# Graph attention block on one core: node products behind the scores, score columns by TensorE, the prologue in another order

## The chip, the cores and the metric

One core of a Trainium2 chip. A time is the device time of one execution in microseconds. TensorE (PE) multiplies matrices into PSUM banks, ScalarE (ACT), VectorE (DVE) and GpSimd (POOL) work elementwise, SyncE (SP) issues the DMAs. Each engine runs its own instructions in the order in which they are written, and waits on semaphores for the others.

## What is computed

The reference, cut to what matters:

```python
h = relu(layernorm(x))                                   # x: 2048 x 512
seq = (h @ W_seq).reshape(2048, 16, 32)                  # 16 heads of 32
s1 = einsum('nhd,d->hn', seq, a1); s2 = einsum('nhd,d->hn', seq, a2)
scores = leaky_relu(s1[:, :, None] + s2[:, None, :], 0.2) + (1 - adj) * -65500
hidden = einsum('hij,jhd->ihd', softmax(scores), seq).reshape(2048, 512)
x = x + elu(hidden @ W_out + b_out)
h = relu(layernorm(x))
# quantised layer: act_quant(h) @ weight_quant(w), relu, act_quant, then adj @ (...)
x = x + layer2(h, adj)
```

## The kernel before, in words

The 2048 nodes are 16 tiles of 128. **Prologue.** One loop of 20 steps (A_STEPS) on every engine; a step t works on different tiles at once. VectorE takes the statistics of tile t+1 (L675, L679), GpSimd makes scale and shift of them (L358 to L367), ScalarE writes relu of the normalised tile as f16 and as f32 (L482, L483), GpSimd subtracts to get the low f16 part (L416), TensorE turns both parts (L1064, eight transposes), VectorE copies them into hT (L755). From hT come the **node products** (L1080, 12 products of 512 columns, seq = h @ W_seq, taken out by seq_out, L737) and the **score products** (L1029, 12 products of 32 columns, taken out at L760). The columns of the score product are W_seq times a1 and a2 for each head: times_a1 on VectorE and value_product on GpSimd multiply, score_columns sums (L652), split_score_columns makes two f16 parts. The largest absolute weight is found first (weights_peak, weights_scale), since it scales the f16 split of W_seq.

In the same loop the adjacency matrix comes in: 16 row groups of 1 MB through three buffers, cast by ScalarE at the steps in CAST (L495), corrected by pairs for empty rows (fix_empty, L718), turned by TensorE (transpose_pair, L1047), and copied into adjT by ScalarE (transposed_low, L458) and VectorE (transposed_high, L723). The turned s1 scores go to memory in four parts (L1055, L501, L281) and come back as rows that are broadcast over the partitions (first_row, L285).

**Heads.** For each head and each group g of four key tiles, mask rows of 2048 queries (for head 0 two halves of 1024) say where s1 + s2 is positive. ScalarE makes ACT_OF[g] of the four rows (first_rows L472, act_rows L522), VectorE the others (own_rows, L685), then VectorE joins the group with the adjacency (L694: first_half, second_half, head_group) and TensorE may use it (attend, L1102 and L1105, 512 products per head). The values of a head are made in values_product, values_high (L530) and values_low (L881). A head's results lie in all eight banks, and VectorE evacuates them in four pairs (L847) between the masks of the next head; the next head's first products on a pair wait for that. Three engines share the mask work by the table ACT_OF and the program's written order; there is no scheduler.

After the 16 heads come the output projection, the second layer and the final products (L1140) with adjT.

## Time and profile before

| | us |
|---|---|
| median of 3 runs | 633.25 (633.06 to 633.49) |
| the profiled execution | 631.44 |
| its span in the trace | 629.6 |

| engine | busy us | share |
|---|---|---|
| TensorE, products | 562.5 | 89% |
| VectorE | 514.1 | 82% |
| ScalarE | 493.2 | 78% |
| GpSimd | 103.5 | 16% |

The span is cut by hand into the prologue (to the first head product at 106 us), the heads (to 487 us), and the rest. A busy share tells little by itself: the question in each stretch is which engine the others wait for there.

### The profile page before, as it was taken

How to read it: one execution, taken by the hardware profiler on the slowest of the kernel's cores; microseconds unless marked ns; L12 is line 12 of the kernel's file. 1: busy time of each engine (PE TensorE's matmuls, PEld its weight loads, DVE VectorE, ACT ScalarE, POOL GpSimd, SP SyncE). 2: the span in 40 equal slices, each digit the busy share in tenths (PEclk: the TensorE clock that was granted, in tenths of full speed). 3: DMA queues.
4: the chain of work that ended last, by engine and by line, in shares of the span. 5: the costliest groups of instructions: out<-in, count | busy, mean ns of one | idle time of the engine just before them, and what ended most of it. 6: DMA issues, size and time to landing. Idle time of an engine off the chain costs nothing.

```text
span 629.6 us, 21187 instructions
## 1 busy us (share of the span) xinstructions
PE 562.5 (89%) x9546; PEld 469.1 (75%) x9546; DVE 514.1 (82%) x644; ACT 493.2 (78%) x388; POOL 103.5 (16%) x180
## 2 busy tenths in 40 slices
PE   1589873866999999999999999999999889999997
PEld 0356543766999999999999999999999444444443
DVE  4888578479999999999999999999984689994321
ACT  4579787799999999999999999999940568885000
POOL 4655510000200000000010050000000364541000
PEclk9999985898999999999999999999999989999999
DMA  6868643321012021212012112101025000000312
GB/s 241 301 241 273 220 171 104 85 69 65 6 70 70 4 70 30 108 70 70 2 70 70 36 36 70 70 3 70 4 72 200 1 1 2 1 1 2 118 67 84
DMA packets 17786, 51.09 MB, mean 81 GB/s; under 512 B 5408, under 2 KB 5664, under 8 KB 13728
## 3 DMA queue, kind: packets, MB, share of 16 engines
q1 hardware_dynamic: 17696, 49.73, 22.6%
q8 instruction: 76, 1.25, 0.8%
q14 instruction: 14, 0.11, 0.1%
HBM read 45.39 MB, written 4.33 MB: 79 GB/s over the span
## 4 chain that ended last, share of the span: by engine, by line
PE 61%; DVE 20%; ACT 7%; issue 7%; DMA 2%; POOL 2%; SPq 1%; DVEq 0%; ACTq 0%; POOLq 0%
PE banks L1102 30%; PE banks L1105 16%; PE banks L1140 9%; ACT region L522 4%; DVE region L694 4%; PE banks L1080 3%; DVE region L685 2%; DVE vstore L1004 2%; DVE region L972 1%; DVE lnst L974 1%; DVE region L984 1%; DMA comb<-in_L_gnn_a 1%; DVE sums L847 1%; DMA s1row<-s_rows 1%; PE banks L1064 1%
## 5 line engine op out<-in xcount | busy, mean ns | idle before, releaser
L522 ACT ACTIVATE region<-s1row,tmps 128x2048 fp8e4<-128x2048 f32 (+1 forms) x176 | 325.6, 1936 | 0.0
L1102 PE MATMUL banks<-vstore,region 128*128 128x132 f16 x2560 | 228.5, 221 | 11.2 <-DVE sums L847 11.2
L1102 PEld LDWEIGHTS banks<-vstore,region 128*128 128x128 fp8e4 x2560 | 227.1, 96 | 11.7 <-issue 11.7
L1105 PE MATMUL banks<-vstore,adjT 128*128 128x66 f16 x2560 | 228.3, 192 | 0.0
L1105 PEld LDWEIGHTS banks<-vstore,adjT 128*128 128x128 fp8e4 x2560 | 226.9, 98 | 0.0
L694 DVE TENSOR_TENSOR region<-region,adjT 128x2048 uint32<-128x2048 uint32 (+1 forms) x68 | 146.7, 2157 | 9.6 <-ACT region L522 9.6
L1102 PE MATMUL banks<-vwork,region 128*128 128x132 f16 x1536 | 140.6, 223 | 10.1 <-issue 9.1
L1102 PEld LDWEIGHTS banks<-vwork,region 128*128 128x128 fp8e4 x1536 | 138.6, 98 | 10.2 <-issue 10.2
L1105 PE MATMUL banks<-vwork,adjT 128*128 128x66 f16 x1536 | 140.3, 194 | 3.2 <-issue 3.2
L1105 PEld LDWEIGHTS banks<-vwork,adjT 128*128 128x128 fp8e4 x1536 | 137.8, 99 | 3.7 <-issue 3.5
L685 DVE TENSOR_SCALAR region<-s1row,tmpn 128x2048 uint8<-128x2048 f32 (+1 forms) x88 | 102.9, 1188 | 2.0 <-DMA s1row<-s_rows 1.8
L847 DVE TENSOR_REDUCE sums<-banks 128x264 f32<-128x528 f32 x64 | 43.5, 700 | 18.0 <-PE banks L1105 18.0
L1140 PE MATMUL banks<-region,adjT 128*128 128x512 f16 x256 | 56.1, 379 | 0.0
L1080 PE MATMUL banks<-region,vwork 128*128 128x512 f16 x192 | 47.9, 403 | 0.0
L1140 PEld LDWEIGHTS banks<-region,adjT 128*128 128x128 fp8e4 x256 | 25.0, 98 | 30.2
L1191 PE MATMUL banks<-wout,region 128*128 128x512 f16 x192 | 45.3, 387 | 0.0
L1009 DVE SCALAR_TENSOR_TENSOR s1row<-banks,fscale,region 128x512 f32<-128x512 f32 x16 | 11.7, 748 | 35.1 <-PE banks L1140 35.1
L437 POOL TENSOR_TENSOR vstore<-seqh,vstore 128x512 f16<-128x512 f32 x16 | 18.6, 1165 | 124.5 <-ACT vstore L565 124.5
L1191 PEld LDWEIGHTS banks<-wout,region 128*128 128x128 f16 x192 | 18.9, 100 | 22.5 <-issue 1.7
L1080 PEld LDWEIGHTS banks<-region,vwork 128*128 128x128 f16 x192 | 18.7, 102 | 21.3 <-issue 4.3
L495 ACT ACTIVATE region<-region 128x2048 uint8<-128x2048 f32 x16 | 30.4, 1899 | 0.0
L565 ACT ACTIVATE vstore<-seqh 128x512 f16<-128x512 f32 x16 | 9.8, 621 | 25.9 <-DVE seqh L867 25.9
(151 smaller groups left out, 577.3 us busy)
## 6 DMA issues: line engine op xcount, KB each, us to landing
region<-in_adj SPq DMA_DIRECT2D x16, 1024.0 KB, 6.4
s1row<-s_rows SPq DMA_DIRECT2D x15, 1024.0 KB, 5.7
region<-in_x SPq DMA_DIRECT2D x16, 256.0 KB, 4.1
region<-in_x SPq DMA_DIRECT2D x4, 1024.0 KB, 10.1
out_x<-s1row SPq DMA_DIRECT2D x16, 256.0 KB, 2.0
seqh<-in_L_gnn_W_seq SPq DMA_DIRECT2D x2, 512.0 KB, 4.6
s1row<-s_rows SPq DMA_DIRECT2D x2, 512.0 KB, 5.4
vstore<-in_L_gnn_W_out SPq DMA_DIRECT2D x1, 1024.0 KB, 9.2
```

Source lines behind the costliest of these rows:

```text
L437: pool.tensor_tensor(hid16[:, t % 2, 1], seqh[:, t].rearrange("p h d -> p (h d)"), hid16[:, t % 2, 0], ALU.subtract).then_inc(hid_low, 1)
L495: act.activation(adjb8[:, v // 2 % 2, :, v % 2], adjf[:, v % AB, :], ACT.Copy, scale=float(MONE8), accum_out=deg[:, v:v + 1]).then_inc(adj ...
L522: act.activation(masks[:, h % 2 * UG + g, jt, a:b], s1row[:, h % 2, a:b], ACT.Sigmoid, bias=tmps[:, g * JG + jt, h:h + 1], scale=SHARP, sa ...
L685: dve.tensor_scalar(masks8[:, h % 2 * UG + g, jt, a:b], s1row[:, h % 2, a:b], tmpn[:, key, h:h + 1], float(ONE8), ALU.is_ge, ALU.mult).the ...
L694: dve.tensor_tensor(masksw[:, slot, :, words], masksw[:, slot, :, words], adjTw[:, keys, words], ALU.bitwise_and).then_inc(masks_ready, 1)
L847: dve.tensor_reduce(sums[:, h % 2, 2 * QB * pair:2 * QB * (pair + 1)].rearrange("p (b t) a c -> p b (t a) c", b=2), parts, AX_X, ALU.add). ...
L1004: dve.tensor_scalar(us[:, u % 2, :], us[:, u % 2, :], ACT_LEVELS, MAGIC, ALU.min, ALU.add).then_inc(us_up, 1)
L1080: ins = pe.matmul(bank[2 + u % 2], hT[:, u % HB, a, c, :], wseq16[:, c, b, :], start=c == 0 and n == 0, stop=c == KC - 1 and n == 2)
L1102: pe.matmul(bank[b][:, q * HC:(q + 1) * HC], masks[:, head % 2 * UG + g, jt, tile], vparts[head % 3][:, key, :], start=key == 0 and q == 0 ...
L1105: ins = pe.matmul(bank[b][:, q * HC + HC // 2:(q + 1) * HC], adjT8[:, key, tile], vparts[head % 3][:, key, HC // 2:HC], start=False, stop= ...
L1140: ins = pe.matmul(bank[t % 8], adjT8[:, jt, t * P:(t + 1) * P], supq[:, jt, :], start=jt == 0, stop=jt == NT - 1)
L1191: ins = pe.matmul(bank[2 + u % 2], hidT[:, u % 2, a, c, :], wout16[:, c, b, :], start=c == 0 and n == 0, stop=c == KC - 1 and n == 2)
```

## The change

All edits are in the prologue and in heads 0 and 1:

- The score columns come from TensorE: W_seq is turned (16 f32 transposes, copied to wT by ScalarE) and multiplied with bdiag, which holds a1 and a2 block by block and is filled by eight small DMAs; VectorE's and GpSimd's products and sums with a1 and a2 are gone.
- The start is in another order: tile 1 is loaded ahead of the second half of W_seq, VectorE makes the high part of one half of W_seq, and tile 0 is turned while the scale is being found.
- In each step of the loop node products of an older tile (SEQ_STEPS, three or four back) come first, then the turning of the newest, then its predecessor's scores (SCORE_STEPS). HB = 8 copies of hT instead of four; the second four lie in the second head's s1row.
- CAST is two steps later; the last three casts stand behind the loop.
- Head 0's first row is asked for at step 12, and the masks of groups 0 and 1 are made from step 14 on.
- Head 0's values are made in two parts, key tiles 0 to 11 (VCUT) and 12 to 15.
- TensorE starts head 0 when all node products are taken out; the last but one pair is turned after the last node product.
- ACT_ROWS says for each group how many rows ScalarE makes: head 0's second half 2, 3, 2, 3 and head 1 3, 2, 3, 2, where both had 3, 3, 3, 2.
- The row of head 1 waits for the last node product; the four parameters are loaded behind it.

```diff
-    HB = 4
+    HB = 8
...
-    ACT_OF = [3, 3, 3, 2]
-    ACT_FIRST = [2, 2, 2, 2]
+    ACT_ROWS = [2, 2, 2, 2] + [2, 3, 2, 3] + [3, 2, 3, 2] + [3, 3, 3, 2] * (H - 2)
+    VCUT = 3 * JG
...
-        CAST = [1, 2, 3, 5, 6, 7, 9, 10, 11, 13, 14, 15, 16, 17, 18, 19]
+        CAST = [3, 4, 5, 7, 8, 9, 11, 12, 13, 15, 16, 17, 18, 19, 20, 21]
         PAIR = [CAST[2 * j + 1] for j in range(NPAIR)]
 
-        SCORE_STEPS = [u + (4 if u < NT // 2 else 3 if u < NT - 2 else 2) for u in range(NT)]
-
-
-        S1T_STEPS = [min(SCORE_STEPS[4 * c + 3] + 2, NT + 2) for c in range(NT // 4)]
+        SEQ_STEPS = [u + (3 if u < 5 else 4) for u in range(NT)]
+        SCORE_STEPS = [max(u + 2, 5 + u // 2) for u in range(NT)]
+
+
+        S1T_STEPS = [SCORE_STEPS[4 * c + 3] + 1 for c in range(NT // 4)]
...
+            def load_bdiag():
+                sp.wait_ge(const_zero, 4)
+                for a, v in enumerate((a1, a2)):
+                    for q in range(P // DH):
+                        sp.dma_start(bdiag[q * DH:(q + 1) * DH, a, q:q + 1], v.rearrange("(d a) -> d a", a=1)).then_inc(bd_in, 16)
...
+            load_x(1)
             sp.dma_start(wseq[:, KC // 2:KC], wseq_rows[:, KC // 2:KC]).then_inc(wseq_in1, 16)
-            for t in range(1, XB):
-                load_x(t)
+            load_x(2)
+            load_x(3)
+            load_bdiag()
             load_adj(0)
...
+            def turned_weights(j):
+
+                act.wait_ge(wTp_ready, j + 1)
+                act.activation(wT[:, j], bank[WT_BANK[j]], ACT.Copy).then_inc(wT_done, 1)
...
+            cast_rows(NT - 3)
+            first_values_high(1, 0, VCUT)
             first_rows(2)
-            values_high(0)
+            transposed_low(NPAIR - 2)
+            first_values_high(2, VCUT, NT)
+            cast_rows(NT - 2)
             first_rows(3)
-            transposed_low(NPAIR - 1)
+            cast_rows(NT - 1)
...
-            def times_a1():
-                dve.wait_ge(arow_in, 32)
-                for c in range(KC):
-                    ins = dve.tensor_tensor(prods[0][:, c], wseq[:, c].rearrange("p (h d) -> p h d", h=H),
-                                            arow[:, 0:1, :].to_broadcast([P, H, DH]), ALU.mult)
-                ins.then_inc(prod0, 1)
-
-            def score_columns(a):
-
-                dve.wait_ge((prod0, prod1)[a], (1, KC)[a])
-                for c in range(KC):
-                    ins = dve.tensor_reduce(wacol[:, c, a * H:(a + 1) * H], prods[a][:, c], AX_X, ALU.add)
-                ins.then_inc(wa_summed, 1)
...
+            def weights_high():
+                link(dve.tensor_scalar(wseq16[:, 2:4, 0, :], wseq[:, 2:4], pc("ws_scale"), None, ALU.mult))
+
+            def weights_low(c):
+                dve.scalar_tensor_tensor(wseq16[:, c:c + 2, 1, :], wseq[:, c:c + 2], pc("ws_scale"),
+                                         wseq16[:, c:c + 2, 0, :], ALU.mult, ALU.subtract).then_inc(wseq_split, 1)
...
+            statistics(0)
+            weights_peak(0)
+            statistics(1)
+            weights_peak(1)
+            dve.tensor_tensor(pc("ws_part"), pc("ws_half0"), pc("ws_half1"), ALU.max).then_inc(ws_part_ready, 1)
+            statistics(2)
+            weights_top()
+            h_turned(0)
+            weights_scale()
+            weights_high()
+            weights_low(2)
+            statistics(3)
+            dve.wait_ge(wseq_high, 1)
+            weights_low(0)
...
-            thresholds(3 * JG, NT)
-            seq_out(NT - 1)
-            transposed_high(NPAIR - 2)
+            seq_out(NT - 4)
+            thresholds(VCUT, NT)
+            first_half(1)
+            fix_empty(NPAIR - 3)
...
+            dve.wait_ge(vals_ready, 2)
+            first_values(1, 0, VCUT)
+            dve.wait_ge(hlow_ready, NT)
+            dve.wait_ge(hTp_ready, NT)
+            own_rows(2, 0, 2, 0, HN)
+            first_values_low(1, 0, VCUT)
+            fix_empty(NPAIR - 2)
+            first_half(2)
+            seq_out(NT - 1)
+            transposed_high(NPAIR - 2)
+            dve.wait_ge(seq_done, NT)
+            first_values(2, VCUT, NT)
+            dve.wait_ge(negs2_ready, 4)
+            own_rows(3, 0, 3, 0, HN)
+            first_values_low(2, VCUT, NT)
+            first_half(3)
+            fix_empty(NPAIR - 1)
...
+            def turn_weights(c, j):
+
+                return pe.transpose(bank[WT_BANK[j]][:, c * P:(c + 1) * P], wseq[:, c, j * P:(j + 1) * P], identf[:])
...
+            def make_columns(j):
+
+                pe.wait_ge(bd_in, 2 * P // DH * 16)
+                pe.wait_ge(wT_done, j + 1)
+                for c in range(KC):
+                    ins = pe.matmul(wacol[:, c, :, j * KC:(j + 1) * KC], wT[:, j, c * P:(c + 1) * P], bdiag[:],
+                                    start=True, stop=True)
...
+                if t in SEQ_STEPS:
+                    u = SEQ_STEPS.index(t)
...
+                    node_products(u, chunks_of[:2])
+                    if u == 0:
+                        pe.wait_ge(wseq_split, 2)
+                    if u == NT - 2:
+                        pe.wait_ge(gdiag_ready, 1)
+                        pe.matmul(bank[0][:, 400:400 + H], ones[0:H, :], gdiag[:], start=True, stop=True).then_inc(gmaxp, 1)
+                    node_products(u, chunks_of[2:]).then_inc(seqp_ready, 1)
+                if t < NT - 2:
+                    turn_h(t - 1)
...
+                if t - 1 in PAIR[:-2]:
+                    transpose_pair(PAIR.index(t - 1))
+                if t <= NT:
                     score_products(t)
...
+            pe.wait_ge(prep_dve, 2)
             pe.wait_ge(staged, 1)
             for g in range(UG):
+                if g == UG - 1:
+                    pe.wait_ge(staged, 2)
                 pe.wait_ge(masks_ready, g + 1)
+                if g == 0:
+                    pe.wait_ge(seq_done, NT)
```

**TensorE in the middle of the loop.** L1064 (now L1090) turns a tile, L1080 (L1108) is a node product, L1029 (L1072) the scores, L1047 (L1138) a pair of adjacency rows. Before:

```order
L1064 MATMUL banks<-identh,region 128x128 x8
L1080 MATMUL banks<-region,vwork 128x512 x12
L1029 MATMUL banks<-expab,vwork 128x32 x12
L1064 MATMUL banks<-identh,region 128x128 x8
L1029 MATMUL banks<-expab,vwork 128x32 x12
L1080 MATMUL banks<-region,vwork 128x512 x12
L1064 MATMUL banks<-identh,region 128x128 x8
L1047 MATMUL banks<-identb,region 128x128 x16
L1029 MATMUL banks<-expab,vwork 128x32 x24
L1080 MATMUL banks<-region,vwork 128x512 x12
```

Now:

```order
L1108 MATMUL banks<-region,s1row 128x512 x12
L1090 MATMUL banks<-identh,region 128x128 x8
L1072 MATMUL banks<-expab,vwork 128x32 x12
L1108 MATMUL banks<-region,vwork 128x512 x12
L1090 MATMUL banks<-identh,region 128x128 x8
L1072 MATMUL banks<-expab,vwork 128x32 x12
L1108 MATMUL banks<-region,vwork 128x512 x12
L1090 MATMUL banks<-identh,region 128x128 x8
L1138 MATMUL banks<-identb,region 128x128 x16
L1072 MATMUL banks<-expab,vwork 128x32 x12
```

The node products between two turnings are the same in number, but belong to older tiles: they stand ahead of the turning, and the scores directly behind it.

**TensorE at the start.** L1035 and L1123 are the two ends of the same small step in the search for the scale; L1079 turns W_seq, L1099 makes the score columns. Before:

```order
L1035 MATMUL banks<-identf,par 1x128
L1037 MATMUL banks<-par,ones 128x1
L1064 MATMUL banks<-identh,region 128x128 x16
L1080 MATMUL banks<-region,vwork 128x512 x12
L1064 MATMUL banks<-identh,region 128x128 x8
L1047 MATMUL banks<-identb,region 128x128 x16
```

Now:

```order
L1079 MATMUL banks<-identf,seqh 128x128 x16
L1123 MATMUL banks<-identf,par 1x128
L1090 MATMUL banks<-identh,region 128x128 x8
L1126 MATMUL banks<-par,ones 128x1
L1099 MATMUL banks<-bdiag,vstore 128x2x4 x8
L1090 MATMUL banks<-identh,region 128x128 x8
L1108 MATMUL banks<-region,vwork 128x512 x12
```

The 16 transposes stand ahead of the search for the scale, and eight column products (which wait for the small loads and ScalarE's copies) ahead of the second tile's turning.

**ScalarE behind the loop,** from the exponentials on. L495 (now L479) is a cast, L472 (L471) two half rows of masks, L458 (L457) a pair's copy, L530 (L540) the high part of head 0's values, L522 the second half's rows. Before:

```order
L509 ACTIVATE expab<-expab 128x512
L511 ACTIVATE uvals<-uvals 128x256
L513 ACT_TABLE_LOAD
L513 ACTIVATE par<-par 128x1
L472 ACTIVATE region<-s1row,tmps 128x1024 x2
L530 ACTIVATE vwork<-vwork 128x2x16x33
L472 ACTIVATE region<-s1row,tmps 128x1024 x2
L458 ACTIVATE adjT<-banks 128x8x128
L522 ACTIVATE region<-s1row,tmps 128x1024 x6
L530 ACTIVATE vstore<-vwork 128x2x16x33
L522 ACTIVATE region<-s1row,tmps 128x1024 x5
```

Now:

```order
L521 ACTIVATE expab<-expab 128x512
L523 ACTIVATE uvals<-uvals 128x256
L525 ACT_TABLE_LOAD
L525 ACTIVATE par<-par 128x1
L479 ACTIVATE region,deg<-region 128x2048
L540 ACTIVATE vwork<-vwork 128x2x12x33
L471 ACTIVATE region<-s1row,tmps 128x1024 x2
L457 ACTIVATE adjT<-banks 128x8x128
L540 ACTIVATE vwork<-vwork 128x2x4x33
L479 ACTIVATE region,deg<-region 128x2048
L471 ACTIVATE region<-s1row,tmps 128x1024 x2
L479 ACTIVATE region,deg<-region 128x2048
```

Three casts and one more pair copy stand among the masks of head 0, and the values come in two parts.

## Rows read from the trace of the kernel before

**Rows 1.** Busy us of each engine in one stretch, granted TensorE clock, DMA share.
```profile
180.00:230.00 50.00, 50.00 (x1137) 50.00 (x1134) 48.92 (x50) 49.08 (x28) 0.00 (x0) 1.00 0.16 56
```

**Rows 2.** Timeline of the start: start us, duration, engine, line, operation, [idle before, releaser].
```profile
7.27 1.22 DVE L621 TENSOR_REDUCE par<-seqh 128x1 f32<-128x1024 f32 x1 [1.11 <-DMA seqh<-in_L_gnn_W_seq]
...
8.83 0.37 PE L1035 MATMUL banks<-identf,par 128*1 128x128 f32 x1 [8.83 <-DVE par L622]
...
13.41 3.57 DVE L644 TENSOR_TENSOR vstore<-seqh,comb 128x512 f32<-128x512 f32 x4 [2.59 <-DMA comb<-in_L_gnn_a]
...
16.91 2.47 DVE L638 SCALAR_TENSOR_TENSOR region<-seqh,par,region 128x1024 f16<-128x1024 f32 x2
...
22.72 1.04 PE L1064 MATMUL banks<-identh,region 128*128 128x128 f16 x8 [8.89 <-POOL region L416]
...
23.54 5.06 PE L1080 MATMUL banks<-region,vwork 128*128 128x512 f16 x12
...
26.13 2.45 DVE L652 TENSOR_REDUCE expab<-vstore 128x16 f32<-128x512 f32 x4
```

**Rows 3.** DMA: GB/s in 40 slices, then issues: count, KB, median us to landing.
```profile
GB/s 241 301 241 273 220 171 104 85 69 65 6 70 70 4 70 30 108 70 70 2 70 70 36 36 70 70 3 70 4 72 200 1 1 2 1 1 2 118 67 84
...
s_rows<-s1T SPq DMA_DIRECT2D x16, 8.0 KB, 3.6
...
par<-in_L_gnn_act_alpha SPq DMA_DIRECT2D x2, 0.5 KB, 9.1
```

**Rows 4.** Groups by line, 34 to 106 us: count, busy us, mean ns, idle before, releaser.
```profile
L495 ACT ACTIVATE region<-region 128x2048 uint8<-128x2048 f32 x13 | 24.7, 1899 | 0.0
...
L416 POOL TENSOR_TENSOR region<-region 128x512 f16<-128x512 f32 x12 | 13.9, 1158 | 0.5 <-ACT region L483 0.5
...
L755 DVE COPY vwork<-banks 128x1024 f16<-128x1024 f16 x13 | 8.9, 686 | 12.7 <-PE banks L1064 12.7
...
L482 ACT ACTIVATE region<-region,lnnm,lnrs 128x512 f16<-128x512 f32 x11 | 8.9, 808 | 6.6 <-POOL lnnm L367 4.1 <-PE banks L1064 2.4
...
L1029 PE MATMUL banks<-expab,vwork 128*128 128x32 f16 x192 | 7.1, 176 | 6.3 <-DVE s L760 4.8 <-DVE expab L659 1.5
...
L1047 PE MATMUL banks<-identb,region 128*128 128x128 bf16 x96 | 6.3, 219 | 0.0
...
L458 ACT ACTIVATE adjT<-banks 128x1024 bf16<-128x1024 bf16 x6 | 6.1, 1017 | 1.9 <-PE banks L1047 1.9
...
L694 DVE TENSOR_TENSOR region<-region,adjT 128x1024 uint32<-128x1024 uint32 x2 | 2.4, 1216 | 0.0
...
L507 ACT ACT_TABLE_LOAD x1 | 1.3, 1283 | 0.0
```

**Rows 5.** Timeline of the last tiles, 79 to 94 us.
```profile
79.32 0.43 SPq L285 DMA_DIRECT2D s1row<-s_rows  x1
...
81.08 0.61 PE L1064 MATMUL banks<-identh,region 128*128 128x128 f16 x8
...
85.98 1.42 DVE L685 TENSOR_SCALAR region<-s1row,tmpn 128x1024 uint8<-128x1024 f32 x2 [1.81 <-DMA s1row<-s_rows]
...
93.55 0.24 DVE L785 TENSOR_SCALAR s<-banks,par 128x32 f32<-128x32 f32 x1
```

**Rows 6.** Timeline of TensorE at the first head product.
```profile
106.02 0.27 PE L1102 MATMUL banks<-vwork,region 128*128 128x132 f16 x1 [9.10 <-issue]
```

**Rows 7.** Timelines of ScalarE and VectorE while heads 0 and 1 fill.
```profile
114.21 1.02 ACT L458 ACTIVATE adjT<-banks 128x1024 bf16<-128x1024 bf16 x1 [7.63 <-PE banks L1047]
...
115.13 6.33 ACT L522 ACTIVATE region<-s1row,tmps 128x1024 fp8e4<-128x1024 f32 x6
...
121.37 1.11 ACT L530 ACTIVATE vstore<-vwork 128x1056 f16<-128x1056 f32 x1
...
122.37 22.33 ACT L522 ACTIVATE region<-s1row,tmps 128x1024 fp8e4<-128x1024 f32 x14
...
150.02 1.32 DVE L847 TENSOR_REDUCE sums<-banks 128x264 f32<-128x528 f32 x2
```

316 lines of the change are left out of this document (163 added, 153 removed).

## Prediction, written before the changed kernel was run

> **What bounds the kernel now.** I read the stretches first. From 180 us on TensorE is busy for all 50.00 us of a 50 us stretch [rows 1], while its first head product, at 106.02 us, comes after 9.10 us of idle time [rows 6]. So the head loop is TensorE's once it is filled, and what is before that, the prologue and heads 0 and 1, is set by something else. The work that closes the filling is the last two evacuations of head 0's banks, which end at 150.02 + 1.32 = 151.34 us [rows 7]; after them TensorE has the remaining heads, layer 2's projection and the final products, of which nothing is changed. I call this point E. Whatever E moves by, the end moves by, as ScalarE, VectorE and TensorE all keep their later order and counts.
>
> Behind E stand three stretches. The **start**: VectorE sits until 13.41 us for the two small vectors a1 and a2 (idle 2.59 us, released by the DMA), multiplies for 3.57 us, and splits the weights until 19.4 us; tile 1 is transposed only at 22.72 us and the first node product starts at 23.54 us, at half clock (12 products in 5.06 us, where the granted clock's full level gives 2.6) [rows 2]. The **steps**: 13 copies of a transposed tile waited 12.7 us for TensorE, and score products waited 6.3 us for VectorE [rows 4]. Tile 15 is transposed at 81.08 us, and its score is taken out at 93.55 + 0.2 = 93.75 us; call this S [rows 5]. In between a row load issued at 79.32 us and VectorE's wait for it (1.81 us) stand in the way of everything behind them [rows 5]. The **filling**: from S to the first head product at 106.02 us [rows 6], then to E. In it ScalarE sits idle 7.63 us ahead of the last transposed pair (114.21), and is afterwards continuous: 6.33 + 1.11 + 22.33 us and on [rows 7]. From S to E it takes 151.34 - 93.75 = 57.6 us.
>
> **The change, part by part.**
>
> *Start.* Gone from VectorE: the wait of 2.59 us, the product with a1 (3.57 us), and eight reductions, whose first four take 2.45 us at 26.13 us and the other four as long [rows 2]. Gone from GpSimd: four products with a2. Added on TensorE: 16 f32 transposes of the weights. The only f32 transpose shown here takes 0.37 us [rows 2]; back to back and overlapped I take 0.35 for the first and 0.3 for the later ones. The second half of the weights was there at 7.27 us [rows 2], but now tile 1's 0.25 MB goes ahead of it, so I take 7.9 us. Then the transposes end at 11.0, the scale's two small TensorE steps and VectorE's three follow, and the scale is ready at about 13.5 us, 2.8 us later than before. ScalarE copies four turned blocks (0.6 us each) and splits one half of the weights (1.1 us): its four wT copies are done at 16.0 us, and that opens the first node product at about 16 us instead of 23.54. At half clock it ends at 21.2; the second tile is turned behind it, the column products (16 with 8 columns, 1 us) and the second node product follow, and tile 3 is turned at 25.5 us. VectorE needs 0.7 + 1.24 + 0.87 + 1.24 us from 13.5 (high half, low half, a tile's statistics, low half) and is done at 17.6, beside this.
>
> The eight small loads that fill the block-diagonal matrix are not in the trace. Each is 32 elements of 4 bytes. Their issue costs about 0.6 us each of SyncE's queue, which puts the first adjacency load 4.8 us later (8.4 instead of 3.65 us); its cast is now in step 3, about 19 us, so a load that takes 6.6 us, as the 0.5 MB row did [rows 5], hides. Their landing: rows of the same element size took 9.1 us, behind 1 MB of adjacency, and the small rows written to memory took 3.6 us [rows 3]. From a last issue at 8 us that is 11.6 to 17.1. I take 11.6, as 1 MB no longer stands ahead of them; TensorE needs them at 11.5. At 17.1 tile 1's transposes, which are queued behind, would start 3.5 us later, and all after them.
>
> *Steps.* Now a step does the node product of a tile four back, turns the newest tile, and then takes the scores of the tile before it. From turning tile 3 to turning tile 15 TensorE has 10 node products (2.6 each, 26.0), 12 turnings (half of 1.04 at full clock, so 0.45 to 0.5: 5.6), 4 pairs of adjacency rows (6.3 us for six in the rows, 0.9 without overlap: 3.6), 14 scores (7.1/16, 0.36 without overlap: 5.0) and three small ones: 40.5 us [rows 2, 4]. Before, the same twelve turnings had 12 node products between them, so 5.2 us go behind the scores even if nothing else moves. ScalarE has over the same steps 24 activations of 0.71, ten casts of 1.90, four copies of 0.92, a table load of 1.28 and two half rows of 1.05: 43 us [rows 4, 7]. Both are near the whole, so neither cover is loose; following tile by tile what each waits for (a cast before the pair's correction, the copy before the node product that uses its bank) I find 6 us of waits on top of 40.5, and take 46.5 to 47: tile 15 is turned at 72.3 us instead of 81.08. The row for head 0 is now asked for in step 12, 15 us before its use in step 14 closes, so the 6.6 us of its load are covered; with only 6 us between them VectorE would wait as before, 1.8 us.
>
> Behind it: node product 2.6, a pair 0.9, the scores of tile 14, VectorE's copies 2.0 and two half rows 1.4 (1.42 for two [rows 5]), then S, at 79.0 us. VectorE spends 0.24 on it.
>
> *Tail, S to the first head product.* Five DMAs and steps are moved behind S. After S VectorE does maxima 0.6, a node copy, thresholds, the masking of group 1 (1.2 us [rows 4]), a correction 1.1 and the maximum's broadcast: 4.6 us. TensorE ends node product 14, pair 5 and the last turning of s1 at S + 7.4. That last one is what ScalarE now waits for. Then it does: two copies 1.2, table 1.28, exponentials 0.7 + 0.4, table 1.28, a cast 1.90, the high parts of head 0's first 12 key tiles (three quarters of 1.11), two half rows 2.1, in all 9.8 us, to S + 17.2 [rows 4, 7]. VectorE masks group 2 (1.2) and takes out the last node product (0.74), and TensorE starts: S + 19.2, so 98.2 us. Before it was S + 12.3. This costs 6.9 us at the start of the heads, but three of the four groups of head 0's first half are masked then, where two were.
>
> *Filling.* ScalarE from S + 17.2 until it has the rows of head 1's group 2: 1.5 (small values and its wait), two pair copies 1.8, two casts 3.8, two half rows 2.1, then head 0's second half with 2 + 3 + 2 + 3 half rows (10.5), high values 1.0, head 1's 3 + 2 + 3 rows of 1.90 (15.2): 36 us, plus 1 us of waits: S + 54. VectorE then masks (2.2), evacuates one pair (0.7), makes two rows (2.4) and evacuates two (1.3): E = S + 61 [rows 7]. The new division takes one half row and one row off ScalarE, 2.96 us, and puts 0.7 + 1.2 us on VectorE, which had waited 9.6 us for ScalarE in this stretch. Without the division E would be 3 us later. ScalarE's 7.63 us idle stretch goes, since the last pair's copy now stands behind two rows.
>
> *Sum.* E before 151.34; now 79.0 + 61 = 140.0. That is 11.3 us less; the profiled run would take 631.44 - 11.3 = 620.1, and against the median of 633.25 (1.8 above the profiled run) 622.0 us.
>
> The table loads stand on ScalarE's path twice in the tail and once in step 14; each takes 1.283 us and nothing idles ahead of it [rows 4]. The Trainium skill's page "ScalarE: Activation LUTs", section "What ACT_TABLE_LOAD costs", adds a drain of about 1.38 us to every switch; by that, an estimate, the two loads in the tail and the one in the step would make 4.1 us more and the result 626.1 us. The row speaks against it, and the sum goes by the row.
>
> **The rivals.**
>
> *The ring of steps decides (slower).* h16 has two buffers: tile t is normalised when tile t-2 is turned, and turning now stands behind a node product. The worst of it over two steps: turning 0.5, a cast 1.9 and a pair copy 0.9 ahead of it on ScalarE, two activations 1.5, GpSimd's low part 1.16, links 0.5, a node product 2.6 and a pair 0.9: 10.0, or 5.0 a step [rows 4]. Twelve such steps give S = 25.5 + 60 + 6.7 = 92.2 and E = 153.2: 1.9 us slower, 635.1. It decides from 4.85 us a step. For it: 12.7 us of waits for turned tiles in before. Against: casts and node products do not fall together in each step, and one of eight steps has neither.
>
> *The adjacency loads decide.* Until the last cast in the loop (83 us) 13 rows, x, the weights and a half row must land, 19.4 MB; five slices of 15.7 us show 241 to 301 and then 220 GB/s [rows 3]. At 241 it is just in time; at 220 it takes 88 us, 7 us late, and the gain falls to 4.3: 629 us. For it: the last slice. Against: in that slice the loads waited for the casts.
>
> *The small loads land at 17 us:* everything 3.5 us later, 625.5 us, inside the forecast's range.
>
> *Nothing waits in the steps:* 40.5 us instead of 46.7 gives S = 73 and E = 134: 616 us, where VectorE, with 3.4 us of work a tile, gets no slack.
>
> **How the numbers follow.** Forecast with its unknown costs, 616 to 629 us: 0.80. Adjacency loads or a mix of delays, 629 to 632: 0.08. Below 616: 0.02. The ring at 4.75 to 5 us, within 0.2% (a measurement tells about 1.3 us from nothing): 0.05. The ring above that, slower by over 0.2%: 0.05. So faster 0.90, same 0.05, slower 0.05, and the range 616 to 629 leaves out 0.20.
>
> **What would show it.** In the changed profile: the first node product near 16 us and no wait for a DMA ahead of it; a pitch of 3.9 us between turned tiles from 25 us on; the last score out near 79; ScalarE waiting once, 3 us, for the last s1 turning; the first head product near 98, with three groups masked; E near 140, and a saturated TensorE behind it. It is wrong if the step pitch is above 4.8, if ScalarE's casts wait for loads, or if TensorE shows new gaps after E.

## The result, and the profile after

| | before | after |
|---|---|---|
| median | 633.37 us (4 runs, 633.06 to 633.50) | 629.06 us (4 runs, 628.73 to 630.34) |
| the profiled execution | 631.44 us | 628.92 us |
| last score out (S) | 93.75 us | 88.07 us |
| first head product | 106.02 us | 107.19 us |
| end of head 0's last evacuations (E) | 151.34 us | 148.95 us |

The ratio is 0.9942, with an interval of 0.9927 to 0.9958: 4.3 us less, where 11.3 us were predicted, and just outside the range of 616 to 629 us.

Set against the kernel before, stretch by stretch in the two profiled executions, E gains 2.4 us in all. The start gives 6.3 us (tile 3 is turned at 26.11 us instead of 32.37). The twelve steps from there to the turning of tile 15 take back 6.6 (55.3 us instead of 48.7). From tile 15's turning to S the kernel is 6.0 us quicker (6.7 instead of 12.7), and from S to E 3.3 slower (60.9 instead of 57.6). So the steps, which were to gain, lost.

I read four places. **The start.** TensorE's timeline of the changed kernel (start us, duration, engine, line, operation, idle before and its releaser), beside [rows 2]:

```profile
10.31 1.06 PE L1090 MATMUL banks<-identh,region 128*128 128x128 f16 x8
...
11.63 1.95 PE L1099 MATMUL banks<-bdiag,vstore 128*128 128x8 f32 x16
13.44 0.61 PE L1090 MATMUL banks<-identh,region 128*128 128x128 f16 x8
15.95 5.28 PE L1108 MATMUL banks<-region,vwork 128*128 128x512 f16 x12 [1.91 <-ACT vstore L485]
...
26.11 0.61 PE L1090 MATMUL banks<-identh,region 128*128 128x128 f16 x8
```

The column products (L1099) follow with no wait for a load, the first node product starts at 15.95 us, and tile 3 is turned at 26.11. Forecast were 16 and 25.5.

**The steps.** First the waits of TensorE from 20 to 90 us (total us, times, longest), then two steps of its timeline, and one of VectorE's:

```profile
PE banks L1108 <- DVE seqh L747: 5.5, 5, 2.2
PE banks L1090 <- POOL region L417: 3.4, 2, 3.2
```

```profile
56.56 2.75 PE L1108 MATMUL banks<-region,s1row 128*128 128x512 f16 x12 [0.35 <-DVE seqh L747]
59.15 0.61 PE L1090 MATMUL banks<-identh,region 128*128 128x128 f16 x8
...
61.29 2.75 PE L1108 MATMUL banks<-region,vwork 128*128 128x512 f16 x12 [1.25 <-DVE seqh L747]
63.88 0.61 PE L1090 MATMUL banks<-identh,region 128*128 128x128 f16 x8
...
66.02 2.75 PE L1108 MATMUL banks<-region,vwork 128*128 128x512 f16 x12 [1.24 <-DVE seqh L747]
```

```profile
59.79 0.69 DVE L756 COPY vwork<-banks 128x1024 f16<-128x1024 f16 x1 [1.81 <-PE banks L1090]
60.40 0.74 DVE L747 TENSOR_SCALAR seqh<-banks,par 128x512 f32<-128x512 f32 x1
```

The pitch, from one turned tile to the next, is 4.73 us here (59.15 to 63.88), and 4.6 us in the mean of the twelve steps. The node product at 61.29 writes into the bank that the one before last filled; that one began at 51.83 us and had ended by 54.6. Its seq_out (L747), which copies the bank out and so frees it, stands on VectorE behind the copy of the newest turned tile (L756). That tile is turned only at 59.15, behind another node product, and VectorE stands idle for 1.81 us ahead of its copy. So TensorE waits 1.25 us in each such step for a job whose data have lain ready for almost 6 us.

The whole of the twelve steps in one row, with the columns: length, busy time of PE, PEld, DVE, ACT and POOL, granted clock, DMA share, GB/s.

```profile
26.11:81.37 55.26, 42.80 (x453) 26.47 (x451) 34.25 (x79) 38.82 (x47) 22.44 (x41) 0.97 0.59 201
```

TensorE was at work for 42.8 us and idle for 12.5.

**The end of the loop.** ScalarE, GpSimd and TensorE ahead of tile 15:

```profile
75.18 1.28 ACT L471 ACT_TABLE_LOAD   x1 [2.89 <-DVE tmps L742]
76.47 2.19 ACT L471 ACTIVATE region<-s1row,tmps 128x1024 fp8e4<-128x1024 f32 x2
78.57 0.80 ACT L494 ACTIVATE region<-region,lnnm,lnrs 128x512 f16<-128x512 f32 x1
79.27 0.80 ACT L495 ACTIVATE region<-region,lnnm,lnrs 128x512 f32<-128x512 f32 x1
...
80.15 1.16 POOL L417 TENSOR_TENSOR region<-region 128x512 f16<-128x512 f32 x1 [5.50 <-ACT region L495]
...
81.37 0.62 PE L1090 MATMUL banks<-identh,region 128*128 128x128 f16 x8 [3.16 <-POOL region L417]
```

ScalarE's first mask rows, now in step 14, wait 2.89 us for the thresholds (L742), which VectorE makes at the end of its step 14. Tile 15's relu is queued behind them, then GpSimd's low part, then TensorE's turning, which waits 3.16 us.

**Behind the last score.**

```profile
88.17 0.60 DVE L821 TENSOR_REDUCE maxes<-s 128x16 f32<-128x256 f32 x1
...
95.16 0.28 ACT L511 ACTIVATE s1T<-banks 128x128 f32<-128x128 f32 x1 [3.22 <-PE banks L1144]
...
107.19 0.27 PE L1198 MATMUL banks<-vwork,region 128*128 128x132 f16 x1 [0.29 <-DVE seqh L747]
...
147.63 1.32 DVE L901 TENSOR_REDUCE sums<-banks 128x264 f32<-128x528 f32 x2
```

In all tables here S is the start of the row of the maxima (L821) less 0.1 us. ScalarE waits once, 3.22 us, for the last s1 turning; the first head product comes 19.1 us behind S, and E = 147.63 + 1.32 = 148.95 us stands 60.9 us behind S. From 180 to 230 us TensorE is busy for all of 50 us as before [rows 1].

### The profile page after: what moved, and what is told of

It is laid out like the page before. It is cut to its first block, busy times and chain, and to the rows that moved or that the text cites. A ratio compares the mean times of both kernels' runs of the same rounds, so it can differ in the third digit from the quotient of the medians.

```text
span 627.1 us, 21276 instructions
## 1 busy us (share of the span) xinstructions
PE 569.8 (91%) x9594; PEld 475.2 (76%) x9594; DVE 510.7 (81%) x638; ACT 491.7 (78%) x390; POOL 99.1 (16%) x177
## 3 DMA queue, kind: packets, MB, share of 16 engines
q8 instruction: 76, 1.25, 0.8%
## 4 chain that ended last, share of the span: by engine, by line
PE 64%; DVE 22%; ACT 6%; issue 5%; POOL 1%; DMA 1%; SPq 0%; DVEq 0%; ACTq 0%; POOLq 0%
PE banks L1198 30%; PE banks L1201 15%; PE banks L1240 9%; PE banks L1108 6%; DVE region L704 5%; ACT region L534 3%; DVE region L697 3%; DVE region L1015 2%; DVE vstore L1047 2%; DVE lnst L1017 2%; DVE region L1027 2%; DVE sums L901 1%; PE banks L1090 1%; DVE seqh L747 1%; DMA seqh<-in_L_gnn_W_seq 1%
## 5 line engine op out<-in xcount | busy, mean ns | idle before, releaser
L1198 PE MATMUL banks<-vwork,region 128*128 128x132 f16 x1536 | 138.7, 222 | 1.7 <-DVE sums L901 1.0
L1201 PE MATMUL banks<-vwork,adjT 128*128 128x66 f16 x1536 | 138.4, 193 | 1.0 <-issue 1.0
L1198 PEld LDWEIGHTS banks<-vwork,region 128*128 128x128 fp8e4 x1536 | 137.0, 97 | 2.2 <-issue 2.1
L697 DVE TENSOR_SCALAR region<-s1row,tmpn 128x2048 uint8<-128x2048 f32 (+1 forms) x90 | 104.8, 1185 | 0.0
L1108 PE MATMUL banks<-region,vwork 128*128 128x512 f16 x96 | 24.5, 410 | 6.6 <-DVE seqh L747 4.7
L479 ACT ACTIVATE region<-region 128x2048 uint8<-128x2048 f32 x16 | 30.3, 1897 | 0.0
L615 ACT ACTIVATE region<-banks 128x1024 f16<-128x1024 f16 x16 | 16.4, 1023 | 13.5 <-PE banks L1268 13.5
```

Source lines behind the costliest of these rows:

```text
L479: act.activation(adjb8[:, v // 2 % 2, :, v % 2], adjf[:, v % AB, :], ACT.Copy, scale=float(MONE8), accum_out=deg[:, v:v + 1]).then_inc(adj ...
L615: act.activation(hidT[:, u % 2].rearrange("p l c n -> p (l c) n"), bank16[u % 2], ACT.Copy).then_inc(hidT_ready, 1)
L697: dve.tensor_scalar(masks8[:, h % 2 * UG + g, jt, a:b], s1row[:, h % 2, a:b], tmpn[:, key, h:h + 1], float(ONE8), ALU.is_ge, ALU.mult).the ...
L1108: ins = pe.matmul(bank[2 + u % 2], hT[u % HB][:, a, c, :], wseq16[:, c, b, :], start=c == chunks_of[0] and n == 0, stop=c == chunks_of[-1] ...
L1198: pe.matmul(bank[b][:, q * HC:(q + 1) * HC], masks[:, head % 2 * UG + g, jt, tile], vparts[head % 3][:, key, :], start=key == 0 and q == 0 ...
L1201: ins = pe.matmul(bank[b][:, q * HC + HC // 2:(q + 1) * HC], adjT8[:, key, tile], vparts[head % 3][:, key, HC // 2:HC], start=False, stop= ...
```

## The experiments

Each time is a median, each ratio is to the kernel before, run beside it on the same chip. S, E and "rest" (the profiled execution's own time less E) are from the profiled execution.

| | time us | ratio (interval) | S | E | E - S | rest |
|---|---|---|---|---|---|---|
| after | 629.06 | 0.9942 (0.9927 to 0.9958) | 88.1 | 149.0 | 60.9 | 480.0 |
| e7, after again | 626.49 | 0.9928 (0.9903 to 0.9954) | 84.8 | 145.7 | 60.9 | 480.1 |
| e1 | 620.79 | 0.9825 (0.9797 to 0.9853) | 79.8 | 140.7 | 60.9 | 479.4 |
| e2 | 626.15 | 0.9908 (0.9878 to 0.9937) | 82.0 | 142.8 | 60.9 | 481.5 |
| e3, both | 617.68 | 0.9767 (0.9740 to 0.9794) | 75.9 | 136.8 | 60.9 | 480.8 |
| e5 | 627.57 | 0.9933 (0.9914 to 0.9951) | 89.7 | 150.5 | 60.9 | 481.2 |
| e9 | 623.42 | 0.9891 (0.9866 to 0.9916) | 82.1 | 143.0 | 60.9 | 480.0 |
| e8 | 630.71 | 0.9978 (0.9961 to 0.9995) | 90.1 | 150.9 | 60.9 | 479.7 |
| e4 | 630.85 | 0.9982 (0.9960 to 1.0003) | 84.9 | 148.2 | 63.3 | 480.4 |
| e15 | 620.83 | 0.9810 (0.9785 to 0.9835) | 76.4 | 139.8 | 63.3 | 481.3 |
| e12, first move of e6 alone | 616.22 | 0.9765 (0.9749 to 0.9781) | 76.2 | 136.4 | 60.2 | 480.7 |
| e6 | 612.63 | 0.9696 (0.9673 to 0.9719) | 75.0 | 132.8 | 57.8 | 479.4 |
| e13, e6 again | 614.22 | 0.9707 (0.9683 to 0.9732) | 75.8 | 133.6 | 57.8 | 481.8 |
| e14 | 613.94 | 0.9710 (0.9686 to 0.9734) | 76.9 | 134.9 | 58.0 | 480.0 |
| e10 | 616.50 | 0.9768 (0.9751 to 0.9785) | 75.6 | 135.9 | 60.3 | 480.4 |
| e11 | 619.66 | 0.9817 (0.9800 to 0.9835) | 75.3 | 138.4 | 63.2 | 480.1 |

The last column carries the frame of the prediction: whatever was edited in the prologue and in heads 0 and 1, the end came 479.4 to 481.8 us behind E, and before at 631.44 - 151.34 = 480.1. And where nothing behind the last score was edited, E came 60.9 us behind S. So every row below is read as an amount on S or on E less S.

### What the steps wait for: e1, e2, e3

e1 turns two lines of VectorE's loop round:

```diff
+                if t - 1 in SEQ_STEPS:
+                    seq_out(SEQ_STEPS.index(t - 1))
                 if t - 1 < NT:
                     h_turned(t - 1)
...
-                if t - 1 in SEQ_STEPS:
-                    seq_out(SEQ_STEPS.index(t - 1))
```

> VectorE takes out a node product before it copies the newest turned tile, in every step of the prologue's loop; nothing else is changed against the changed kernel. Theory A (the ring through VectorE: TensorE turns tile t-1, VectorE copies it and only then frees a node bank, and TensorE's next node product waits for that): TensorE's waits for the node copy (5.5 us in the rows, 1.24 in a full step) vanish, the pitch of turned tiles falls from 4.73 to about 4.0 us, the last score is out near 81 instead of 88.05, and the time is near 622. Theory B (the double buffer of normalised tiles with ScalarE's casts sets the pitch): the waits for the node copy vanish too, but TensorE then waits for GpSimd's low part instead, the pitch stays above 4.5 us and the time is within 1.3 us of the changed kernel's 629.1.

620.79 us; S at 79.8, which is 5.0 us ahead of e7's (e7 is the changed kernel once more; why it is the one to compare with stands at e7) and 8.3 ahead of the first profile's. The mean pitch falls to 3.9 us. TensorE's waits in e1 from 20 to 90 us, and the turnings on both sides of a full step:

```profile
PE banks L1090 <- POOL region L417: 3.4, 1, 3.4
...
PE banks L1108 <- DVE seqh L747: 0.5, 1, 0.5
```

```profile
55.50 0.61 PE L1090 MATMUL banks<-identh,region 128*128 128x128 f16 x8
...
58.84 0.61 PE L1090 MATMUL banks<-identh,region 128*128 128x128 f16 x8
```

The wait for seqh falls from 5.5 to 0.5 us, and what is left of it stands behind the last score; this full step takes 3.34 us instead of 4.73. The wait for GpSimd ahead of tile 15 stays. Since nothing was taken off any engine and h16 has its two buffers as before, neither VectorE's amount of work nor the ring of h16 was what set the pitch; the place of seq_out in VectorE's queue was.

e2 makes the thresholds of step 14 ahead of the copy instead of at the step's end:

```diff
+                if t == NT - 2:
+                    thresholds(0, VCUT)
...
                 if t == NT - 2:
-                    thresholds(0, VCUT)
                     dve.wait_ge(negs2_ready, 2)
```

> The thresholds of the first 12 tiles are made at the head of step 14 on VectorE instead of behind that step's score. Theory: ScalarE, which waited 2.89 us for them with its first mask rows, normalises tile 15 some 2 us earlier, TensorE's 3.16 us wait for that tile shrinks to about 1, and the last score comes out near 86: 627. Rival: the table load and two mask rows in front of tile 15 hold it anyway, since the row load or the turned tile comes last: 629, no change.

626.15 us, S at 82.0, 2.9 us ahead of e7. In medians the two differ by only 0.3 us, less than their intervals, so the worth of this edit is read from the traces and from e3 against e1. Here the waits are the other way round:

```profile
PE banks L1109 <- DVE seqh L747: 5.5, 5, 2.2
...
PE banks L1091 <- POOL region L417: 0.8, 2, 0.5
```

e3 holds both edits.

> Both of the edits above. If the ring and the late thresholds are two separate losses, the gains add: some 9 us against the changed kernel, 620. If they sit on the same slack, the time is that of the better one alone, 622.

617.68 us, S at 75.9: 8.9 us ahead of e7, where e1 and e2 alone give 5.0 and 2.9; the median is 3.1 us under e1's. The two losses are separate. That 8.9 is more than 7.9 comes from e1, whose S hides a part of its gain: its tile 3 was turned 0.6 us later than e7's, and behind the wait of 3.4 us for tile 15 its turning and node product took 1.03 and 3.69 us instead of 0.62 and 2.75. From the turning of tile 3 to S it is 60.4 us in e7, 54.8 in e1, 57.8 in e2 and 50.7 in e3. So where no slowed product disturbs the comparison (e2 to e3) the place of seq_out is worth 7.1 us, and that of the thresholds 2.6 (e7 to e2).

The twelve steps from tile 3 to tile 15 in e7, then in e3, with the columns as above:

```profile
24.44:78.14 53.70, 41.25 (x452) 25.95 (x451) 34.65 (x79) 38.71 (x47) 22.50 (x41) 1.00 0.63 215
```

```profile
25.20:69.23 44.03, 40.64 (x453) 25.62 (x451) 33.70 (x78) 38.41 (x47) 22.47 (x41) 1.00 0.74 256
```

The work is nearly the same (41.3 and 40.6 us); the idle time falls from 12.4 to 3.4 us.

### The same wait from TensorE's side: e5 and e9

If the copy is late because its tile is turned behind a node product, turning first must help as well. e5 puts turn_h(t - 1) ahead of the node product in all steps, e9 from step 4 on:

```diff
-                if NT - 2 <= t <= NT:
+                if 4 <= t <= NT:
                     turn_h(t - 1)
...
-                if t < NT - 2:
+                if t < 4:
                     turn_h(t - 1)
```

> The changed kernel with one thing undone: in every step TensorE turns the newest tile ahead of the node product, as before the change, where it stood behind it. VectorE keeps its order (copy of the turned tile, then seq_out). Theory A (a node bank is freed by seq_out, which stands on VectorE behind the copy of a tile that TensorE turns only after a node product; 0.69 + 0.74 us less the scores' 0.36 is the wait of about 1.2 us a step): the copy and seq_out now run while the node product runs, so the wait for seqh falls from 5.5 us to under 1, the pitch from 4.6 to about 3.9 to 4.1, the last score out from 85-88 us to about 80-82, and the time to 621-624 us. Rival B (VectorE's 3.4 us a tile or ScalarE's 43 us for twelve steps set the pitch): no change, 629 us. Rival C (turning first, TensorE waits for GpSimd's low part with the node product queued behind it, which is why the order was changed): slower than the changed kernel, 631 us or more, with TensorE idle ahead of the turning by more than 6 us.

e5 took 627.57 us, none of the three numbers (its profiled execution took 631.71 us, 4 us above the median, so its S is late too). The wait for seqh did fall to 0.5 us, the one behind the last score, but tile 2's turning now waited ahead of the first node product, which came at 19.97 us, and tile 15's wait for GpSimd was followed by a node product of 5.25 us instead of 2.75. This run mixed the start with the steps; e9 parts them.

> The changed kernel with TensorE turning the newest tile ahead of the node product from step 4 on only, so that the start (tile 2 turned behind the first node product) stays as changed. e5 did it from step 2: the first node product came at 19.97 us (15.95) because tile 2's turning waited 2.83 us for GpSimd, and the wait for seqh fell from 5.5 to 0.5 us. Theory A (the node bank freed behind the copy of the turned tile is what the steps wait for): with the start kept, the last score out comes 3 to 5 us earlier than in e7 (84.85 us), 80 to 82 us, the time 622 to 624 us. Rival (the ring of h16: what the banks give, the waits for GpSimd's low part take back): the waits of TensorE for GpSimd grow from 3.4 us by as much as those for seqh fall, the time stays at 626 to 629 us.

623.42 us, S at 82.1. Waits of e9:

```profile
PE banks L1090 <- POOL region L417: 6.2, 4, 3.2
...
PE banks L1108 <- DVE seqh L747: 0.5, 1, 0.5
```

Both are right in part. The node bank's wait goes (5.5 to 0.5 us) and 2.7 us of S come back against e7, but 2.8 us more are waited for GpSimd's low part, and behind the longest of the added waits a node product took 4.25 us instead of 2.75. The expectation lays such waits to the two buffers of h16. The trace shows another cause for that one:

```profile
40.14 0.19 POOL L366 TENSOR_SCALAR lnve<-lnmv 128x1 f32<-128x1 f32 x1 [3.33 <-DVE lnmv L691]
...
41.29 1.16 POOL L417 TENSOR_TENSOR region<-region 128x512 f16<-128x512 f32 x1
...
42.50 0.85 PE L1090 MATMUL banks<-identh,region 128*128 128x128 f16 x8 [1.93 <-POOL region L417]
```

The low part of this tile (L417) stands on GpSimd behind the scale of the next tile (L366), which waited 3.33 us for VectorE's statistics (L691). Ahead of its relu (L494) ScalarE has in e9 no wait but 2.1 us for GpSimd's scale, so a full buffer of h16 is not seen to hold it up. Turning the tile behind the node product, as changed, gives this chain time; e1's order frees the bank. Both together, as in e1, give more than e9 does.

### The same kernel again, and the small loads: e7 and e8

> The changed kernel once more, beside the others of this call. 629 us and a ratio of 0.994 to 0.996. The last score out came at 88.05 us in its first profile and at 84.9 in that of the version with the old division, whose code up to there is the same; one node product took 4.10 us at about 46 us in the first. If that half-clock product is chance, this profile may show either; if it belongs to the kernel, it stands at 46 us again.

626.49 us and S at 84.8 instead of 88.1. Of the 3.2 us, 1.7 arise ahead of tile 3's turning (the first node product took 5.28 us from 15.95 in the first profile and 4.34 us from 15.47 in e7), and the other 1.5 in these rows, changed kernel first, then e7:

```profile
44.77 1.24 PE L1138 MATMUL banks<-identb,region 128*128 128x128 bf16 x16 [1.77 <-DVE region L728]
...
46.17 4.10 PE L1108 MATMUL banks<-region,s1row 128*128 128x512 f16 x12
```

```profile
43.09 1.07 PE L1138 MATMUL banks<-identb,region 128*128 128x128 bf16 x16 [1.77 <-DVE region L728]
...
44.30 2.75 PE L1108 MATMUL banks<-region,s1row 128*128 128x512 f16 x12
```

Behind the same idle time of 1.77 us the clock fell in one execution and not in the other; the mean granted clock from 30 to 50 us is 0.91 and 1.00. What decides it is not shown. So one execution of this kernel may differ from another by some 3 us before a line is changed, and I compare the S of a version with e7's, where most of the loop is at full clock as in e1, e2 and e3.

e8 issues the eight small loads behind the first adjacency load:

```diff
             load_x(3)
-            load_bdiag()
             load_adj(0)
+            load_bdiag()
```

> The changed kernel with the eight small loads of a1 and a2 issued behind the first adjacency load of 1 MB instead of ahead of it; nothing else moves. Theory of the prediction (small loads behind 1 MB land some 9 us after their issue, and tile 1's turning is queued behind the products with them): the column products start at 16 to 18 us instead of 11.6, the first node product at about 17 to 19 instead of 15.95, and all after it by up to as much; the time 629 + 1 to 3 = 630 to 632 us. Rival (the landing is set by the fixed time of a load alone, some 2 to 4 us from the issue): column products at 12 us, no change, 629 us.

630.71 us, ratio 0.9978, S at 90.1. TensorE in e8:

```profile
13.71 3.59 PE L1099 MATMUL banks<-bdiag,vstore 128*128 128x8 f32 x16 [2.28 <-DMA bdiag<-in_L_gnn_a]
17.15 1.01 PE L1090 MATMUL banks<-identh,region 128*128 128x128 f16 x8
```

The loads' landing grows from 3.6 to 5.9 us (median), which is neither 9 nor 2 to 4; the column products start 2.1 us later, and the first node product (17.96 us) 2.0 later than in the first profile. The median is 4.2 us above e7's, more than that delay. In the profiled executions S is 5.2 us later than e7's: 2.0 us of it are there when tile 3 is turned, and 3.2 arise behind it, nearly all at two node products that took 4.16 and 4.04 us instead of 2.75. How the 4.2 us of the medians divide between the delay and the clock is not shown.

### The division of rows: e4, e15, e10, e14

e4 is the changed kernel with the old division, e15 is e3 with it:

```diff
-    ACT_ROWS = [2, 2, 2, 2] + [2, 3, 2, 3] + [3, 2, 3, 2] + [3, 3, 3, 2] * (H - 2)
+    ACT_ROWS = [2, 2, 2, 2] + [3, 3, 3, 2] * H
```

> The changed kernel with the old division of the mask rows of heads 0 and 1 (3, 3, 3, 2). Prediction's claim: ScalarE is the bound in the filling, so point E comes 2.96 us later and the time is 632.0. Rival: VectorE's own queue is as late, since it waited only 3.5 us for ScalarE in this stretch of the changed kernel, and the difference is under 1 us: 629.5.

> e3 with the old division of rows (3, 3, 3, 2 throughout): the division's price where the waits in the steps are gone. On the changed kernel it was 2.4 us from S to E (63.3 against 60.9) where the prediction had 3. Behind S the code is the same, so E less S should again be 63.3 us against 60.9 in e3, and the time 617.7 + 2.4 = 620.1 us. If the division's worth hangs on when the row of head 1 lands (asked for behind the last node product), it is another number here.

E less S is 63.3 us in both, 60.9 with the new division in both: the term is 2.4 us, whatever the steps do. In medians it is 3.2 us for e15 against e3, each ratio uncertain by 1.6 us; e4's median of 630.85 lies between the two that were expected.

e14 and e10 move a half row and a row more to VectorE (2, 2, 2, 3 and 3, 2, 2, 2), e14 on e13 and e10 on e12. (e6, e12 and e13 come in the next section.) The expectations of e10, e11 and e12 speak of e6, but the kernels of these three hold only the first of e6's two moves.

> e13 with ACT_ROWS 2, 2, 2, 3 for head 0's second half and 3, 2, 2, 2 for head 1, so a half row and a row more on VectorE. On e12 the same step gave nothing (E less S 60.3 against 60.1 us). The last evacuations wait there for the masks of head 1's group 2, whose number of rows on ScalarE it does lower. Theory (the division's worth is used up: the joins now wait for VectorE's own rows, no more for ScalarE's): 0 to 0.5 us either way, 612.6 us. Rival (in e12 it was hidden behind ScalarE's wait for pair 5, which is gone here): 2.4 us less, 610.2 us.

> e6 with one more half row of head 0 and one more row of head 1 moved from ScalarE to VectorE: ACT_ROWS 2, 2, 2, 3 and 3, 2, 2, 2. It is as large a step as the change's own, which the traces put at 2.4 us (E less S 63.3 us with the old division, 60.9 with the new). If ScalarE still sets E (it is busy for 41.07 of 42 us there, VectorE for 34.8), E comes another 2 to 3 us earlier, at about 130.3 (132.81 in e6), and the time is 610 us. If VectorE's 1.9 us more meets what is left of its slack, E stays within 1 us and the time is 612 us, with ScalarE's idle time in 95 to 137 us grown by some 3 us.

Nothing is gained: 58.0 against 57.8 us from S to E, and 60.3 against 60.2. VectorE's waits in e13 from 95 to 137 us, then in e14:

```profile
DVE region L705 <- ACT region L535: 3.5, 3, 2.1
DVE region L705 <- ACT region L471: 2.9, 1, 2.9
```

```profile
DVE region L705 <- ACT region L471: 2.9, 1, 2.9
DVE region L705 <- ACT region L535: 1.7, 1, 1.7
```

The joins' wait for ScalarE's rows falls by 1.8 us, and VectorE's added rows cost 0.7 us (half of the 1.42 in [rows 5]) and 1.2 us: the one eats the other. The first step paid because VectorE still waited there for ScalarE's rows: 9.6 us before the change (from 106 to 151 us), and 7.5 us in e15 (from 95 to 137), where e13 has 3.5.

### ScalarE behind the last score: e6, e12, e13, e11

e6 is e3 with two moves: the last s1 turning goes to the front of TensorE's step, and ScalarE does the exponentials ahead of pair 5's copy.

```diff
-                if t in S1T_STEPS[:last]:
+                if t in S1T_STEPS:
                     turn_s1(S1T_STEPS.index(t))
...
-                if t == S1T_STEPS[last]:
-                    turn_s1(last)
...
-                if t - 1 in PAIR:
+                if t - 1 in PAIR and t < NT + 2:
                     transposed_low(PAIR.index(t - 1))
...
             act.activation(pc("warm"), pc("one"), ACT.Sigmoid)
+            transposed_low(NPAIR - 3)
```

> e3 (seq_out first, thresholds first) and two moves behind the last score: TensorE turns the last four tiles of s1 ahead of node product 14 and pair 5, and ScalarE does the exponentials and their two table loads ahead of its copy of pair 5. In e3 ScalarE stands idle 3.22 us from 79.8 to 83.02 us for that turning. Theory (E is ScalarE's, so what ScalarE is late by at the first head product, E is late by): the copy of s1T starts at about 79.9, the exponentials' input is there at 81.5, ScalarE's wait falls from 3.2 to under 0.8, the first head product comes at about 92.5 (95.05 in e3), E (end of head 0's last two evacuations) at about 134 (136.79), the time 615 us. Rival (the first head product is TensorE's and VectorE's, through node product 15 and its seq_out): the first head product moves, but E stays within 0.5 us of e3's and so does the time, 617.7.

> e6 again, as the level that e10 and e11 of this call are read against: 612.6 us.

> The very kernel of e6, both moves (s1 turned first, exponentials ahead of pair 5's copy). The kernels of e10, e11 and e12 held only the first of the two moves on top of e3, not the second: e12 is e3 with the s1 turning moved alone, and e10 and e11 are e12 with their edits. So the share of the second move is e12 less this run: E less S was 60.1 us in e12 and 57.7 us in e6. Expected here: 57.7 us from S to E, and 612.5 to 613.5 us, 3 us under e12's 616.2. If e6's 612.6 us was its call's luck, it comes out at 615 to 616 us.

e12 (first move alone) gives 616.22 us and E less S of 60.2; e6 and e13 (both) 612.63 and 614.22 us and 57.8 twice. e13's median is 0.7 us above its expectation; E less S is what repeats. ScalarE in e12, then in e6:

```profile
80.00 0.26 ACT L511 ACTIVATE s1T<-banks 128x128 f32<-128x128 f32 x1
82.76 1.02 ACT L457 ACTIVATE adjT<-banks 128x1024 bf16<-128x1024 bf16 x1 [2.50 <-PE banks L1139]
83.80 1.28 ACT L519 ACT_TABLE_LOAD   x1
```

```profile
78.76 0.26 ACT L511 ACTIVATE s1T<-banks 128x128 f32<-128x128 f32 x1
79.04 1.28 ACT L519 ACT_TABLE_LOAD   x1
...
83.08 1.01 ACT L457 ACTIVATE adjT<-banks 128x1024 bf16<-128x1024 bf16 x1
```

With s1 turned early, the wait of 3.22 us only moves on: ScalarE stands 2.50 us for pair 5, the next thing in its queue. The second move fills that hole with the exponentials, and both waits are gone. Of the 3.2 us, 3.0 arrive at E.

e11 adds a pair of table loads to e12's kernel, behind the exponentials:

```diff
             act.activation(pc("warm"), pc("one"), ACT.Sigmoid)
+            act.activation(pc("warm_exp2"), pc("one"), ACT.Exp)
+            act.activation(pc("warm2"), pc("one"), ACT.Sigmoid)
```

> e6 with one more pair of table loads on ScalarE behind the exponentials (Exp, then Sigmoid, each on one column), in the stretch that is ScalarE's up to E. By the rows (1.283 us for a load, 0.2 us for the activation of one column, nothing between) E moves by 2.9 us and the time to 615.5 us. The Trainium skill's page ScalarE: Activation LUTs, section What ACT_TABLE_LOAD costs, adds a drain of about 1.38 us to each switch; by that, an estimate, it is 5.7 us and 618.3 us.

```profile
86.70 1.28 ACT L526 ACT_TABLE_LOAD   x1
88.00 0.20 ACT L526 ACTIVATE par<-par 128x1 f32<-128x1 f32 x1
88.21 1.28 ACT L527 ACT_TABLE_LOAD   x1
89.50 0.20 ACT L527 ACTIVATE par<-par 128x1 f32<-128x1 f32 x1
89.61 1.90 ACT L479 ACTIVATE region<-region 128x2048 uint8<-128x2048 f32 x1
```

From 86.70 to 89.61 the added pair takes 2.9 us, E less S grows by 3.0 us against e12 and the median by 3.4. A switch costs 1.3 us and the work of its activation here. The Trainium skill's page "ScalarE: Activation LUTs", section "What ACT_TABLE_LOAD costs", adds a drain of about 1.38 us to each; by that, an estimate, it would have been 5.7 us, and the measurement decides against it for this place.

## Why the prediction was wrong

- **The frame held.** The end lies 480 us behind E in every version, and E 60.9 us behind S (predicted 61). The first head product stood at S + 19.1 (19.2), ScalarE waited once between S and the exponentials, for the last s1 turning, 3.22 us (3).
- **The start held.** First node product 15.95 us (16), tile 3 turned at 26.11 (25.5), the small loads landed ahead of their use; issued later, they delayed the first node product by 2.0 us (e8).
- **The steps failed.** The step of the prediction that fell is "following tile by tile what each waits for I find 6 us of waits on top of 40.5". From tile 3's turning to tile 15's it was 81.37 - 26.11 = 55.3 us in the first profile and 53.7 in e7, instead of 72.3 - 25.5 = 46.8. TensorE was at work for 42.8 us between them, so the work was sized within 2.3 us, and more than half of that is the slowed node product (4.10 us for 2.75). The waits were 12.5 us instead of 6. Two of them made the difference: the one for the node bank that VectorE frees behind the copy of the turned tile (e1: 5.0 us of S at the least, 7.1 between e2 and e3) and the one for the first mask rows, which hold up tile 15 (e2: 2.9 us of S). The prediction's bracket does name "the copy before the node product that uses its bank", but its 6 us are not worked out wait by wait, so how much of this wait was in them, and why it came out too small, stays open. With both gone (e3) 3.4 us of waits are left, S is 75.9 and E 136.8 us, 3 us better than the forecast.
- **The named ring was the wrong ring.** The rival "ring of steps" was to decide from 4.85 us a step, by h16's two buffers. The full steps came out at 4.73 us and the mean at 4.6, close to it, but by the two node banks. ScalarE did stand idle for 1.32 us ahead of the relu at 64.58 us, right behind the turning at 63.88; but the low part of the tile turned there had been ready since 60.5 us (L417 at 59.30), so TensorE did not wait for that buffer. With the node banks freed in time (e1, e3) the same work runs at 3.9 and 3.7 us a step with h16 unchanged.
- **The division** was 2.4 us in the traces, not 3, and it is used up: a second step of the same size gives nothing.
- **Behind tile 15** the time to S was 6.7 us, as forecast. The items that the prediction lists for it add up to more than 7, and the overlap that brings them down to 6.7 is not worked out there, so this agreement is in part luck.
- **The clock.** The profiled execution of the changed kernel had S 3.2 us later than e7's, for the clock, and yet lay at its median, while that of before lay 1.9 us under its own. The prediction carried 1.8 us of such a distance over to the changed kernel. So a part of the 7.0 us between 622.0 and 629.06 changes from run to run: by medians e7 is 5.7 us faster than before (632.16 and 626.49), the first comparison 4.3, while the two ratios, 0.9928 and 0.9942, do not differ beyond their intervals. e7's 626.49 us lies inside the range of 616 to 629. That the first comparison fell just outside is therefore in part chance; that the waits of the steps were twice what was forecast holds for both.
- **The other rivals:** no cast waited for a load (ScalarE's casts have no idle time ahead of them), so the adjacency loads did not decide; the small loads were in time.

Where the expected gain went, in S against the forecast of 79.0: 0.6 us at the start and 8.5 us in the steps (1.4 of them in the slowed node product).

## What to carry to other kernels

When work is put in another order, the moment at which a buffer comes free moves too, and need not move with the work that fills it: list for every bank and buffer the instruction that frees it, and what stands ahead of that instruction on its engine. On an in-order engine put the job whose data have been ready longest ahead of the one that waits for the newest. And a wait removed from a queue is worth only what the next instruction in that queue doesn't wait for itself (e12 against e6).

## What was unexpected

The clock: TensorE behind an idle time of 1.77 us kept the full level (2.4 GHz; 2.75 us for 12 products) in one execution, and in another of the same program the next node product took 4.10 us, partly at the half level (1.2 GHz): the mean granted clock from 46.17 to 50.11 us was 0.65. With the first node product (5.28 or 4.34 us) that moves S and E by 3.2 us, as much as most edits here. A reader who compares two profiles should first compare the durations of such groups of equal work.
